# Weights of a two-layer network sent inside the attention block, and feature rows turned in two halves

## The chip, the core and the metric

The kernel runs as one program on one core of a Trainium2 chip. The metric is the time of one execution on the device in microseconds (us), and a kernel's time is the median of several executions. The core has five engines with a queue each: TensorE for matrix products (PE in the rows; its loading of the stationary operand, which runs beside the products, is PEld), VectorE (DVE), ScalarE (ACT), GpSimd (POOL), and SyncE (SP), which in this kernel issues nearly all transfers between the chip's memory and the core's on-chip memory. A queue runs in its own order, and engines meet by semaphores. The time before is 1840.38 us, the median of three executions (1838.41 to 1842.47).

## What is computed

A network of two layers over a graph of 1250 nodes with 768 features. Each layer adds a graph part and an attention part to its input, and then a part with experts. The change lies in the second layer, whose graph part is:

```python
h = gat_conv(x, src, dst, W1, a_src1, a_dst1, b1, HEADS)   # four heads of 64
h = relu(h)
h = gat_conv(h, src, dst, W2, a_src2, a_dst2, b2, 1)       # one head of 256
h = relu(h)
h = relu(h @ Wm1 + bm1)                                    # 256 to 256
return h @ Wm2 + bm2                                       # 256 to 768
```

Beside it the layer has a linear attention: `q`, `k` and `v` are products of the normalised input with `w_qkv`, and the result goes through `w_proj`. After both, every row goes to one of four experts by a small gate (`Wg`, `bg`).

## The kernel before, in words

The 1250 nodes are ten tiles of 125 rows. `program` runs one stage after another; a stage is a block in which each engine has its own list of instructions, and the next block starts when all engines have come to the end of this one. `k.recycle()` between stages is a short block of its own, in which GpSimd clears the semaphores of the stage that is over. On-chip buffers belong to a scope and are given back when it closes; a semaphore made by `lasting_sem` is not cleared by `recycle`.

The change touches three neighbouring stages. `front` makes the keys, values and first features of layer 1. `attention` (from line 2155) holds the queries and the projection of the attention part, interleaved by hand on TensorE with both layers of the graph part. Its buffer `mixer_W` (`W`, 128 x 6 x 768 floats) holds the key weights, then the query weights, then the projection's weights; the projection (`project`, line 2273) is its last reader, and each finished tile raises `projected`. The VectorE adds each projected tile to the rows (`add`, line 2486), which raises `added`.

The second graph layer runs in two parts (`parts = 2`) of five tiles of target rows each. After a part's ten products (line 2347), VectorE's `finish(q)` divides, adds the bias and takes the positive part for the part's five tiles (lines 2505 to 2511), and counts `tidy` up by two. At the end TensorE turns each of the ten tiles by two transposes (line 2366) into one of two PSUM banks, and ScalarE copies each to `GT` (line 2448), which is the input of the two-layer network. SyncE's list in `attention` ends with the loads of the second layer's arms (`g2.load_arms`).

`last_rows` (line 151) is the stage after it. There SyncE first loads the weights of the two-layer network (`Mlp.load`: `Wm1`, `bm1`, `Wm2`, `bm2`, the last spread over 125 partitions by two transfers), then the gate's weights and bias (`RowRouter.load`), then the first-layer weights of the four experts (`load_more`), and then stores rows as they come (`route.keep`). TensorE waits for all of the network's weights and runs its first layer (`up`, line 1154), with ScalarE storing its results, then its second layer tile by tile (`down`, line 1174), in turn with the gate's work. VectorE waits for the gate's transfers (`gate_vector`), then adds `bm2` to all ten tiles of rows (line 1184), and then adds each tile of the product (line 1187), takes statistics and normalises.

After `last_rows` come the four experts (`experts_layer`), which end the program.

Of the kernel before, what the change touches and what calls it, by code (L numbers as in the profile page):

```python
# [18 lines left out]
F32 = mybir.dt.float32  # L19
# [5 lines left out]
ALU = mybir.AluOpType  # L25
# [30 lines left out]
class Chain:  # L56


    def __init__(self, eng, sem, base=0):
        self.eng, self.sem, self.base, self.n = eng, sem, base, 0  # L60
# [51 lines left out]
def chunks_of(dram):  # L112
    return dram.rearrange("(k p) n -> p k n", p=128)
# [40 lines left out]
def last_rows(nc, k, mlp, route, load_more):  # L154

    with nc.Block() as block:
        @block.sync
        def _(sp):
            with nc.allow_non_contiguous_dma(reason="one bias value per partition"):
                mlp.load(sp)  # L160
                route.load(sp)
            load_more(sp)
            route.keep(sp)
            mlp.arrived(sp)

        @block.tensor
        def _(pe):
            mlp.up(pe)
            route.gate_tensor(pe)
            for t in range(NT):  # L170
                mlp.down(pe, t)
                if t >= 1:
                    route.turn(pe, t - 1)
                if t >= 2:
                    route.score(pe, t - 2)
                if t >= 3:
                    route.turn_back(pe, t - 3)
            route.turn(pe, NT - 1)
            route.score(pe, NT - 2)
            route.turn_back(pe, NT - 3)  # L180
            route.score(pe, NT - 1)
            route.turn_back(pe, NT - 2)
            route.turn_back(pe, NT - 1)

        @block.scalar
        def _(act):
            mlp.scalar(act)
            for t in range(NT):
                route.root(act, t)
                if t >= 1:  # L190
                    route.store(act, t - 1)
                if t >= 2:
                    route.copy(act, t - 2)
            route.store(act, NT - 1)
            route.copy(act, NT - 2)
            route.copy(act, NT - 1)

        @block.vector
        def _(dve):
            route.gate_vector(dve)  # L200
            for t in range(NT):
                mlp.vector(dve, t)
                route.statistics(dve, t)
                if t >= 3:
                    route.choose(dve, t - 3)
                route.normalise(dve, t)
            for t in range(NT - 3, NT):
                route.choose(dve, t)
            route.finish(dve)
# [914 lines left out]
class Mlp:  # L1124


    def __init__(self, nc, k, name, w1, b1, func, w2, b2, src, chunks, hidden, ctx):
        sb = lambda n, sh: ctx.enter_context(nc.sbuf_tensor(f"{name}_{n}", sh, F32))
        self.k, self.weights, self.func, self.src, self.chunks = k, (w1, b1, w2, b2), func, src, chunks
        self.loaded, self.made, self.stored, self.out, self.added, self.rested = (  # L1130
            k.sem(f"{name}_{s}") for s in ("loaded", "hidden", "stored", "out", "added", "rested"))
        self.outs = hidden // 128
        self.A, self.B = sb("w1", [128, chunks, hidden]), sb("w2", [128, self.outs, D])
        self.ba, self.bb, self.G = sb("b1", [128, self.outs]), sb("b2", [PT, D]), sb("h", [128, self.outs, N])

    def load(self, sp):
        w1, b1, w2, b2 = self.weights
        sp.dma_start(self.A[:], chunks_of(w1)).then_inc(self.loaded, 16)
        sp.dma_start(self.ba[:], b1.rearrange("(k p) -> p k", p=128)).then_inc(self.loaded, 16)
        sp.dma_start(self.B[:], chunks_of(w2)).then_inc(self.loaded, 16)  # L1140
        send(sp, self.bb, spread(b2, D), self.loaded)

    def arrived(self, sp):
# [34 lines left out]
    def vector(self, dve, t):  # L1178

        k = self.k  # L1180
        if t == 0:
            dve.wait_ge(self.loaded, 48 + BOTH)
            for i in range(NT):
                dve.tensor_tensor(k.X[:, i, :], k.X[:, i, :], self.bb[:], ALU.add).then_inc(self.rested, 1)
        dve.wait_ge(self.out, t + 1)
        dve.wait_ge(self.rested, t + 1)
        dve.tensor_tensor(halves(k.X[:, t, :]), pair_bank(k, t), halves(k.X[:, t, :]), ALU.add).then_inc(self.added, 1)
        dve.wait_ge(self.added, t + 1)
# [963 lines left out]
                                 op1=ALU.mult).then_inc(self.weights, 1)  # L2152


def attention(nc, k, a, hx, AS8, RUN, W, kvS, W2, GT):

# [20 lines left out]
    with ExitStack() as ctx:  # L2179
# [16 lines left out]
        with nc.Block() as block:  # L2196
            @block.sync
            def _(sp):
                with nc.allow_non_contiguous_dma(reason="one value per partition"):
                    for i, v in enumerate(("L1_mix_ln_out_g", "L1_mix_ln_out_b")):  # L2200
                        sp.dma_start(gc[:, i, :], a[v].rearrange("(k p) -> p k", p=128)).then_inc(affine, 16)
                    sp.dma_start(bc[:], a["L1_gnn_b1"].rearrange("(h p) -> p h", p=width)).then_inc(biases, 16)
                sp.dma_start(bb[:], spread(a["L1_gnn_b2"], HID)).then_inc(wide_bias, 16)
                row = sums[width:width + 1, :].rearrange("o (p c) -> o p c", c=NT)
                g1.write_rows(sp)
                g1.load_arms(sp, 0)
                g1.load_arms(sp, 1)
                for h in range(heads):
                    if h + 2 < heads:
                        g1.load_arms(sp, h + 2)  # L2210
                    if h == heads - 1:
                        sp.wait_ge(queries, NT)
                        sp.dma_start(W[:], chunks_of(a["L1_mix_w_proj"])).then_inc(proj_weights, 16)
                    sp.wait_ge(taken, h + 1)
                    sp.dma_start(RD[:], row).then_inc(cols, 16)
                    sp.wait_ge(inverted, 2 * h + 2)
                    inverse = k.inverse_rows[h:h + 1, :].rearrange("o n -> (o n)")
                    sp.dma_start(inverse.rearrange("(p c) -> p c", c=NT), RD[:]).then_inc(rows, 16)
                    sp.wait_ge(rows, 16 * (h + 1))
                    if h:  # L2220
                        sp.wait_ge(related, h)
                    sp.dma_start(tmp, spread(inverse, N, width)).then_inc(opened, 16)
                g2.write_rows(sp)
                g2.load_arms(sp, 0)

            @block.tensor
            def _(pe):
# [130 lines left out]
                            project(9, (v - 14) // 2)  # L2358
                for t in range(NT):
                    if t == 0:  # L2360
                        pe.wait_ge(tidy, 2 * parts)
                        pe.wait_ge(added, NT)
                    if t >= 2:
                        pe.wait_ge(row_kept, t - 1)
                    for c in range(2):
                        mm = pe.transpose(k.PS[:, 6 + t % 2, c * PT:(c + 1) * PT], G[:, t, c * 128:(c + 1) * 128],
                                          k.ident[0:PT, 0:PT])
                    mm.then_inc(row_turned, 1)
# [213 lines left out]
def program(nc, a, out):  # L2582
    with ExitStack() as ctx:
# [55 lines left out]
                gcn(nc, k, a, load_expert, route)  # L2639
            experts_layer(nc, k, "moe0", EXP0, 2, a["L0_ffn_b_fc"], a["L0_ffn_w_proj"], a["L0_ffn_b_proj"], W1, w1_loaded, None)  # L2640

        with nc.sbuf_tensor("GT", [128, 2, N], F32) as GT:
            with ExitStack() as c1:
                tile = lambda n, sh, d=F32: c1.enter_context(nc.sbuf_tensor(n, sh, d))
                k.FT, k.CT = tile("FT_layer1", [128, KD, N]), tile("CTb", [PT, NT, N], U16)
                hx, AS8 = tile("hx", [PT, NT, HEADS1, HID // HEADS1 + 1]), tile("AS8", [PT, NT, 2 * HEADS1])
                RUN, W = tile("RUN", [128, HEADS1, N]), tile("mixer_W", [128, KD, D])
                kvS, W2 = tile("kvS", [PT, D]), tile("gat2_W", [128, 2, HID + 2])
                front(nc, k, a, hx, AS8, RUN, W, kvS, W2, GT)
                attention(nc, k, a, hx, AS8, RUN, W, kvS, W2, GT)  # L2650
            k.recycle()
            with ExitStack() as c1:
                mlp = Mlp(nc, k, "gmlp", a["L1_gnn_Wm1"], a["L1_gnn_bm1"], ACT.Relu, a["L1_gnn_Wm2"], a["L1_gnn_bm2"],
                          GT, 2, HID, c1)
                route = RowRouter(nc, k, "moe1_rt", a["L1_ffn_Wg"], a["L1_ffn_bg"], EXP1, 1, False, c1)
                W1, w1_loaded = first_weights(last, "moe1", EXP1, "right")
                k.x_kept = k.lasting_sem("x_kept")
                last_rows(nc, k, mlp, route, lambda sp: load_experts(sp, a["L1_ffn_W1"], W1, w1_loaded, EXP1))
# [28 lines left out]
```

## Time and profile before

| what | us |
|---|---|
| median of three executions | 1840.38 |
| the profiled execution | 1841.84 |
| its span, first to last instruction | 1839.9 |
| what lies around the span | 1.9 |
| mean granted TensorE clock | 0.941 of full |

| engine | busy us | share of the span | instructions |
|---|---|---|---|
| PE (products) | 1598.2 | 87% | 6298 |
| DVE | 945.8 | 51% | 1871 |
| ACT | 661.4 | 36% | 1247 |
| POOL | 360.8 | 20% | 308 |

All times of rows are microseconds from the start of the span of the one profiled execution. The share of a whole span says little about one stage; the rows below are therefore read around the border of `attention` and `last_rows`, which lies at about 1612 us. A row of a wait names who waited, what it waited for, the microseconds in all, how often, and the longest. In a row of the timeline the first two numbers are start and duration, and brackets hold the idle time of that engine ahead of it and what ended it. SPq rows are SyncE issuing transfers; the transfers themselves run on.

### The profile page before, as it was taken

What the parts mean: (1) busy time and instruction counts of PE and PEld (TensorE: products, weight loads), DVE (VectorE), ACT (ScalarE), POOL (GpSimd) and SP (SyncE); (2) the same over time, 40 slices, a digit from 0 to 9 for tenths busy, and PEclk for the clock granted to TensorE, in tenths of its full rate; (3) what the DMA queues carried; (4) which work ended last, traced back from release to release, by engine and by line L of the source; (5) the groups of instructions that cost most, each with busy time, mean ns of one, the idle gap of its engine ahead of it and who ended that gap; (6) DMA issues with size and microseconds to landing.
All of it is one profiled execution on the core that took longest, in us unless ns stands there. A gap on an engine that the chain in (4) does not pass through costs nothing. (4 is left out here: it accounts for less than half of the span.)

```text
span 1839.9 us, 18864 instructions
## 1 busy us (share of the span) xinstructions
PE 1598.2 (87%) x6298; PEld 973.3 (53%) x6299; DVE 945.8 (51%) x1871; ACT 661.4 (36%) x1247; POOL 360.8 (20%) x308
## 2 busy tenths in 40 slices
PE   3989999599899999399999599996888899876798
PEld 2655555366565555266665356663444366644464
DVE  6745555799994222311111377654777554546122
ACT  2445554564331111011111234324888534322111
POOL 0577876000000000143443000000000000000453
PEclk9988999899999999599999799998999899988899
DMA  6210001200302332834442921012110100065564
GB/s 160 52 35 2 2 2 3 70 1 1 85 1 81 113 101 65 254 111 132 124 124 81 251 73 34 17 55 56 28 35 8 66 1 28 1 197 175 145 172 127
DMA packets 91316, 140.98 MB, mean 77 GB/s; under 512 B 49480, under 2 KB 61756, under 8 KB 90988
## 3 DMA queue, kind: packets, MB, share of 16 engines
q1 hardware_dynamic: 54758, 92.32, 17.4%
q0 software_dynamic: 34912, 47.66, 10.2%
q8 instruction: 44, 0.72, 0.2%
q10 hardware_dynamic: 1568, 0.01, 0.1%
q14 instruction: 34, 0.28, 0.0%
HBM read 109.35 MB, written 34.10 MB: 78 GB/s over the span
## 5 line engine op out<-in xcount | busy, mean ns | idle before, releaser
L1562 POOL DMA_INDIRECT moe_ring<-normal_rows,LT x40 | 48.5, 1212 | 1153.4 <-DVE LT L1505 1105.2
L272 POOL DMA_INDIRECT edge_list<-KEY,EPOS x160 | 195.1, 1219 | 116.1 <-DVE EPOS L1415 56.0
L1624 PE MATMUL PS<-moe_W,moe_ring 128*125 x480 | 166.6, 498 | 3.0 <-ACT moe_ring L1686 3.0
L1646 PE MATMUL PS<-moe_W,moe_ring 128*125 x480 | 161.6, 486 | 2.1 <-ACT moe_ring L1696 2.1
L341 PE MATMUL PS<-dst_hot,src_hot 125*125 125x500 bf16 (+1 forms) x630 | 124.1, 355 | 21.0 <-DVE dst_hot L469 21.0
L806 PE MATMUL PS<-XN_layer,gcn_block 125*125 125x384 f32 x400 | 135.1, 495 | 0.0
L2260 PE MATMUL PS<-attention_P,hx 125*65 125x500 f32 (+1 forms) x240 | 98.7, 556 | 34.7 <-DVE attention_P L2151 34.6
L1624 PEld LDWEIGHTS PS<-moe_W,moe_ring 128*125 128x125 f32 x480 | 89.0, 192 | 60.8 <-issue 8.8
L1744 DVE TENSOR_TENSOR moe_ring<-PS,moe_ring 125x768 f32<-125x768 f32 x40 | 38.3, 958 | 161.2 <-PE PS L1646 161.2
L1646 PEld LDWEIGHTS PS<-moe_W,moe_ring 128*125 128x125 f32 x480 | 87.0, 188 | 57.1 <-issue 2.6
L341 PEld LDWEIGHTS PS<-dst_hot,src_hot 125*125 125x125 bf16 x630 | 84.0, 143 | 61.8 <-DVE dst_hot L469 24.5
L469 DVE TENSOR_SCALAR dst_hot<-iota_nodes,edge_ends 125x1250 bf16<-125x1250 f16 x210 | 114.4, 545 | 0.0
L2149 DVE TENSOR_TENSOR attention_P<-attention_P,RUN 125x1250 f32<-125x1250 f32 (+1 forms) x60 | 74.1, 1235 | 65.6 <-ACT attention_P L2142 65.6
L1686 ACT ACTIVATE moe_ring<-PS 128x750 f32<-128x750 f32 x40 | 31.9, 797 | 198.9 <-PE PS L1613 198.9
L806 PEld LDWEIGHTS PS<-XN_layer,gcn_block 125*125 125x125 f32 x400 | 74.7, 190 | 52.0 <-issue 2.0
L1736 DVE COPY moe_ring<-PS 125x384 f32<-125x384 f32 x40 | 22.3, 558 | 145.0 <-PE PS L1624 145.0
L406 ACT ACTIVATE count_part<-PS 125x500 uint16<-125x500 f32 (+1 forms) x126 | 62.1, 524 | 73.0 <-PE PS L341 73.0
L2273 PE MATMUL PS<-mixer_W,FT_layer 128*125 128x384 f32 x240 | 82.8, 500 | 5.8 <-ACT FT_layer L2386 3.6
L2237 PE MATMUL PS<-mixer_W,FT_layer 128*125 128x384 f32 x240 | 84.0, 503 | 3.1 <-DVE attention_rows L2456 3.1
L1838 PE MATMUL PS<-mixer_W,FT_layer 128*125 128x384 f32 x240 | 81.7, 498 | 3.0 <-ACT FT_layer L1894 3.0
L1696 ACT ACTIVATE moe_ring<-PS,moe_bs 128x125 f32<-128x125 f32 x120 | 35.2, 364 | 136.7 <-PE PS L1634 136.7
L2260 PEld LDWEIGHTS PS<-attention_P,hx 125*65 125x65 f32 x240 | 33.5, 145 | 95.9 <-issue 66.7
(350 smaller groups left out, 2790.9 us busy)
## 6 DMA issues: line engine op xcount, KB each, us to landing
moe_W<-in_L_ffn_w_fc SPq DMA_DIRECT2D x8, 1152.0 KB, 7.6
moe_W<-in_L_ffn_w_proj SPq DMA_DIRECT2D x8, 1152.0 KB, 14.0
moe_W<-in_L_ffn_W SPq DMA_DIRECT2D x8, 1152.0 KB, 11.3
normal_rows<-moe_rt_Z SPq DMA_DIRECT2D x20, 336.0 KB
front_YG<-y_rows SPq DMA_DIRECT2D x10, 672.0 KB
attention_arms<-arms_rows SPq DMA_DIRECT2D x10, 546.9 KB
mixer_W<-in_L_mix_w_qkv SPq DMA_DIRECT2D x2, 2304.0 KB, 9.0
X<-in_x SPq DMA_DIRECT2D x5, 672.0 KB
```

The costliest lines, as they stand in the source:

```text
L272: pool.indirect_dma_start(out=k.edge_list, out_offset=bass.IndirectOffsetOnAxis(ap=k.EPOS[:, c:c + 1], axis=0), in_=k.KEY[:, c:c + 1], in_ ...
L341: mm = pe.matmul(bank(p, n), hs[:, s, :], hd[:, s, lo:lo + n], start=(c == 0), stop=(c == EPER - 1))
L406: act.activation(part[:, g % 2, lo:lo + n], bank(p, n), ACT.Copy).then_inc(kept, 1)
L469: dve.tensor_scalar(hd[:, s, :], iota[:], ends[:, 1, e:e + 1], None, ALU.is_equal).then_inc(hot, 1)
L806: mm = pe.matmul(k.PS[0:PT, 2 * (d % 2) + h, 0:HALF], block_of[:, d % 2, s, :], HS[:, s, h * HALF:(h + 1) * HALF], start=(s == 0), stop=(s ...
L1624: mm = pe.matmul(k.PS[0:PT, 2 + j % 2, 0:F0], XT[:, c, :], W1[:, bass.ds(e, 1), c, :].rearrange("p o n -> p (o n)"), start=(c == 0), stop= ...
L1646: mm = pe.matmul(k.PS[0:PT, 5 + h, 0:HALF], GT[:, c, :], W2[:, bass.ds(e, 1), c, h * HALF:(h + 1) * HALF].rearrange("p o n -> p (o n)"), s ...
L1838: mm = pe.matmul(k.PS[0:PT, bank + h, 0:HALF], k.FT[:, c, t * PT:(t + 1) * PT], weights[:, c, h * HALF:(h + 1) * HALF], start=(c == 0), st ...
L2149: dve.tensor_tensor(p, p, self.P2[:, u % 2, 0:n], ALU.max).then_inc(self.larger, 1)
L2237: mm = pe.matmul(k.PS[0:PT, PAIR + h, 0:HALF], k.FT[:, c, q * PT:(q + 1) * PT], W[:, c, h * HALF:(h + 1) * HALF], start=(c == 0), stop=(c ...
L2260: mm = pe.matmul(ACC[:, b, 0:n], hx[:, t, h, :], P1[:, u % 3, lo:lo + n], start=(t == 0), stop=(t == NT - 1))
L2273: mm = pe.matmul(k.PS[0:PT, 6 + h, 0:HALF], k.FT[:, c, t * PT:(t + 1) * PT], W[:, c, h * HALF:(h + 1) * HALF], start=(c == 0), stop=(c == ...
```

## The change

`Mlp` no longer has buffers of its own for its weights. It gets a room, which is `mixer_W`, whose scope is widened to take in `last_rows`. Its loads are issued by SyncE at the end of its list in `attention`, behind a wait for the tenth projected tile, and no longer at the head of `last_rows`; the semaphore of the loads is a lasting one. The order of the loads becomes `Wm1`, `Wm2`, `bm1`, `bm2`. The hidden features and the other semaphores of `Mlp` are made where they were, by `open`. TensorE's turning of rows no longer waits for both parts ahead of tile 0: it waits for the first part (`tidy` at 2) ahead of tile 0 and for the second (`tidy` at 4) ahead of tile 5. The wait for all ten `added` stays ahead of tile 0.

```diff
@@ last_rows, SyncE
             with nc.allow_non_contiguous_dma(reason="one bias value per partition"):
-                mlp.load(sp)
                 route.load(sp)
@@ class Mlp
-    def __init__(self, nc, k, name, w1, b1, func, w2, b2, src, chunks, hidden, ctx):
...
+    def __init__(self, k, name, w1, b1, func, w2, b2, src, chunks, hidden, room):
...
+        self.loaded = k.lasting_sem(f"{name}_loaded")
...
+        first, second = chunks * hidden, self.outs * D
+        self.A = room[:, 0:first].rearrange("p (c f) -> p c f", c=chunks)
+        self.B = room[:, first:first + second].rearrange("p (c d) -> p c d", c=self.outs)
+        self.bb = room[0:PT, first + second:first + second + D]
+        self.ba = room[:, first + second + D:first + second + D + self.outs]
+
+    def open(self, nc, ctx):
...
     def load(self, sp):
         w1, b1, w2, b2 = self.weights
-        sp.dma_start(self.A[:], chunks_of(w1)).then_inc(self.loaded, 16)
-        sp.dma_start(self.ba[:], b1.rearrange("(k p) -> p k", p=128)).then_inc(self.loaded, 16)
-        sp.dma_start(self.B[:], chunks_of(w2)).then_inc(self.loaded, 16)
+        sp.dma_start(self.A, chunks_of(w1)).then_inc(self.loaded, 16)
+        sp.dma_start(self.B, chunks_of(w2)).then_inc(self.loaded, 16)
+        sp.dma_start(self.ba, b1.rearrange("(k p) -> p k", p=128)).then_inc(self.loaded, 16)
         send(sp, self.bb, spread(b2, D), self.loaded)
@@ attention, SyncE
                 g2.load_arms(sp, 0)
+                sp.wait_ge(projected, NT)
+                with nc.allow_non_contiguous_dma(reason="one bias value per partition"):
+                    mlp.load(sp)
@@ attention, TensorE
                 for t in range(NT):
                     if t == 0:
-                        pe.wait_ge(tidy, 2 * parts)
                         pe.wait_ge(added, NT)
+                    if t % nt == 0:
+                        pe.wait_ge(tidy, 2 * (t // nt + 1))
                     if t >= 2:
                         pe.wait_ge(row_kept, t - 1)
@@ program
-        with nc.sbuf_tensor("GT", [128, 2, N], F32) as GT:
+        with nc.sbuf_tensor("GT", [128, 2, N], F32) as GT, nc.sbuf_tensor("mixer_W", [128, KD, D], F32) as W:
+            mlp = Mlp(k, "gmlp", a["L1_gnn_Wm1"], a["L1_gnn_bm1"], ACT.Relu, a["L1_gnn_Wm2"], a["L1_gnn_bm2"],
+                      GT, 2, HID, W[:].rearrange("p c d -> p (c d)"))
...
-                RUN, W = tile("RUN", [128, HEADS1, N]), tile("mixer_W", [128, KD, D])
+                RUN = tile("RUN", [128, HEADS1, N])
...
+                mlp.open(nc, c1)
```

## Rows read from the trace of the kernel before

**Rows 1.** Waits from 1600 to 1640: who, for what, us in total, times, longest.

```profile
ACT GT L2448 <- PE PS L2366: 16.0, 5, 14.6
PE PS L1154 <- DMA gmlp_b<-in_L_gnn_bm: 11.3, 1, 11.3
DVE X L1184 <- DMA moe_rt_bg<-in_L_ffn_bg: 11.0, 1, 11.0
```

**Rows 2.** Chain that ended last, its first piece: start, us, what.

```profile
1689.87 0.04 issue
```

**Rows 3.** Timeline of the end of the attention block.

```profile
1594.09 6.67 PE L2347 MATMUL PS<-hx,attention_P 125*125 125x257 f32 x30
1594.29 0.96 DVE L2486 TENSOR_TENSOR X<-PS,X 125x768 f32<-125x768 f32 x1 [1.37 <-PE PS L2273]
1600.79 0.17 DVE L2505 TENSOR_SCALAR attention_RD<-PS 125x5 f32<-125x5 f32 x1 [5.54 <-PE PS L2347]
...
1604.27 0.83 DVE L2511 TENSOR_SCALAR attention_arms<-attention_arms 125x1280 f32<-125x1280 f32 x1
...
1605.15 5.70 PE L2366 MATMUL PS<-ident,attention_arms 125*128 125x125 f32 x20 [4.39 <-DVE attention_arms L2511]
...
1608.16 0.80 ACT L2448 ACTIVATE GT<-PS 128x250 f32<-128x250 f32 x2 [0.35 <-PE PS L2366]
...
1610.46 0.80 ACT L2448 ACTIVATE GT<-PS 128x250 f32<-128x250 f32 x2 [0.35 <-PE PS L2366]
```

**Rows 4.** Timeline of the start of the stage after it.

```profile
1612.65 0.40 SPq L1138 DMA_DIRECT2D gmlp_w<-in_L_gnn_Wm  x1
1612.75 0.12 DVE L1245 MEMSET moe_rt_LG<- 125x80 f32 x1 [7.66 <-PEq L88]
...
1614.12 0.91 SPq L105 DMA_DIRECT2D gmlp_b<-in_L_gnn_bm  x2
1615.07 0.38 SPq L1217 DMA_DIRECT2D moe_rt_G<-in_L_ffn_Wg  x1
1615.84 0.65 SPq L1219 DMA_DIRECT2D moe_rt_bg<-in_L_ffn_bg  x1
1616.56 8.91 SPq L1510 DMA_DIRECT2D moe_W<-in_L_ffn_W  x4
...
1622.11 11.70 PE L1154 MATMUL PS<-GT,gmlp_w 128*128 128x500 f32 x24 [11.27 <-DMA gmlp_b<-in_L_gnn_bm]
...
1623.90 8.78 DVE L1184 TENSOR_TENSOR X<-X,gmlp_b 125x768 f32<-125x768 f32 x10 [11.03 <-DMA moe_rt_bg<-in_L_ffn_bg]
...
1637.32 0.96 DVE L1187 TENSOR_TENSOR X<-PS,X 125x768 f32<-125x768 f32 x1 [4.64 <-PE PS L1174]
```

**Rows 5.** Timeline, SyncE: first store of rows.

```profile
1640.84 0.78 SPq L105 DMA_DIRECT2D x_rows<-X  x2
```

**Rows 6.** Stretches: us; busy PE, PEld, DVE, ACT, POOL; PEclk, DMA share, GB/s.

```profile
1622.10:1628.00 5.90, 5.89 (x8) 2.52 (x9) 4.10 (x5) 0.68 (x1) 0.00 (x0) 0.51 1.02 349
1628.00:1634.40 6.40, 5.81 (x18) 2.94 (x16) 4.67 (x6) 3.04 (x6) 0.00 (x0) 1.00 0.93 327
```

**Rows 7.** Stretches, same columns: two other restarts of TensorE.

```profile
1464.00:1467.50 3.50, 3.50 (x7) 1.91 (x6) 0.00 (x0) 0.00 (x0) 0.00 (x0) 0.51 0.29 91
...
1715.00:1720.00 5.00, 4.47 (x7) 2.47 (x8) 0.00 (x0) 0.29 (x1) 0.96 (x1) 0.50 0.64 143
```

**Rows 8.** Timeline: where TensorE starts in these two.

```profile
1461.87 4.81 PE L2273 MATMUL PS<-mixer_W,FT_layer 128*125 128x384 f32 x7 [3.57 <-ACT FT_layer L2386]
...
1715.53 6.35 PE L1624 MATMUL PS<-moe_W,moe_ring 128*125 x12 [1.08 <-ACT moe_ring L1686]
```

**Rows 9.** DMA issues: out<-in engine op xcount, KB each, us from issue to landing.

```profile
open_W<-in_L_gnn_W SPq DMA_DIRECT2D x1, 2304.0 KB, 20.4
...
mixer_W<-in_L_mix_w_proj SPq DMA_DIRECT2D x1, 2304.0 KB, 8.5
...
attention_gc<-in_L_mix_ln_out_g SPq DMA_DIRECT2D x1, 3.0 KB, 2.6
```

More of the change, by code:

```diff
@@ L1124 @@
 class Mlp:
-    def __init__(self, nc, k, name, w1, b1, func, w2, b2, src, chunks, hidden, ctx):
[L1128 to L1131, printed above, removed]
-        self.outs = hidden // 128
-        self.A, self.B = sb("w1", [128, chunks, hidden]), sb("w2", [128, self.outs, D])
-        self.ba, self.bb, self.G = sb("b1", [128, self.outs]), sb("b2", [PT, D]), sb("h", [128, self.outs, N])
+    def __init__(self, k, name, w1, b1, func, w2, b2, src, chunks, hidden, room):
+        self.k, self.name, self.weights, self.func, self.src, self.chunks = k, name, (w1, b1, w2, b2), func, src, chunks
+        self.loaded = k.lasting_sem(f"{name}_loaded")
+        self.outs = hidden // 128
+        first, second = chunks * hidden, self.outs * D
[4 more added lines that the diff above has]
+    def open(self, nc, ctx):
+        self.made, self.stored, self.out, self.added, self.rested = (
+            self.k.sem(f"{self.name}_{s}") for s in ("hidden", "stored", "out", "added", "rested"))
+        self.G = ctx.enter_context(nc.sbuf_tensor(f"{self.name}_h", [128, self.outs, N], F32))
     def load(self, sp):
         w1, b1, w2, b2 = self.weights
-        sp.dma_start(self.A[:], chunks_of(w1)).then_inc(self.loaded, 16)
-        sp.dma_start(self.ba[:], b1.rearrange("(k p) -> p k", p=128)).then_inc(self.loaded, 16)
-        sp.dma_start(self.B[:], chunks_of(w2)).then_inc(self.loaded, 16)
+        sp.dma_start(self.A, chunks_of(w1)).then_inc(self.loaded, 16)
+        sp.dma_start(self.B, chunks_of(w2)).then_inc(self.loaded, 16)
+        sp.dma_start(self.ba, b1.rearrange("(k p) -> p k", p=128)).then_inc(self.loaded, 16)
         send(sp, self.bb, spread(b2, D), self.loaded)
@@ L1183, in vector @@
             for i in range(NT):
-                dve.tensor_tensor(k.X[:, i, :], k.X[:, i, :], self.bb[:], ALU.add).then_inc(self.rested, 1)
+                dve.tensor_tensor(k.X[:, i, :], k.X[:, i, :], self.bb, ALU.add).then_inc(self.rested, 1)
         dve.wait_ge(self.out, t + 1)
@@ L2152, in weigh, with attention @@
                                  op1=ALU.mult).then_inc(self.weights, 1)
-def attention(nc, k, a, hx, AS8, RUN, W, kvS, W2, GT):
+def attention(nc, k, a, hx, AS8, RUN, W, kvS, W2, GT, mlp):
     heads, width = HEADS1, HID // HEADS1
@@ L2646, in program @@
                 hx, AS8 = tile("hx", [PT, NT, HEADS1, HID // HEADS1 + 1]), tile("AS8", [PT, NT, 2 * HEADS1])
-                RUN, W = tile("RUN", [128, HEADS1, N]), tile("mixer_W", [128, KD, D])
+                RUN = tile("RUN", [128, HEADS1, N])
                 kvS, W2 = tile("kvS", [PT, D]), tile("gat2_W", [128, 2, HID + 2])
                 front(nc, k, a, hx, AS8, RUN, W, kvS, W2, GT)
-                attention(nc, k, a, hx, AS8, RUN, W, kvS, W2, GT)
+                attention(nc, k, a, hx, AS8, RUN, W, kvS, W2, GT, mlp)
             k.recycle()
             with ExitStack() as c1:
-                mlp = Mlp(nc, k, "gmlp", a["L1_gnn_Wm1"], a["L1_gnn_bm1"], ACT.Relu, a["L1_gnn_Wm2"], a["L1_gnn_bm2"],
-                          GT, 2, HID, c1)
+                mlp.open(nc, c1)
                 route = RowRouter(nc, k, "moe1_rt", a["L1_ffn_Wg"], a["L1_ffn_bg"], EXP1, 1, False, c1)
```

## The prediction

> **What bounds the kernel now.** Over the whole span TensorE is busy for 87%, but the change touches one border between two stages, so I read that border. The list of waits from 1600 to 1640 comes first [rows 1]: ScalarE waits up to 14.6 us for the turned rows, TensorE 11.3 us for the network's weights, VectorE 11.0 us for the gate's bias. All three engines stand still at the same time, so this is no average over hidden waits. The timeline gives the order [rows 3, 4]. The last products of the second graph layer end at 1594.09 + 6.67 = 1600.76. Then VectorE alone works, the five steps of `finish(1)`, from 1600.79 to 1604.27 + 0.83 = 1605.10. Then TensorE and ScalarE turn ten tiles, from 1605.15 to 1610.46 + 0.80 = 1611.26. The two short closings of blocks bring the next stage's first instruction to 1612.75. SyncE issues the network's loads from 1612.65, and TensorE stands until 1622.11. The chain of waits, which is followed back from the end, starts only at 1689.87 [rows 2], so it says nothing of this stretch; but all engines pass the closing of `last_rows` just before that time, so what arrives earlier at that closing ends the program earlier.
>
> **The change, part by part.**
>
> *Turning by halves.* Tiles 0 to 4 need `finish(0)`, long over, and all ten `added`; the tenth add starts at 1594.29 and takes 0.96 [rows 3]. So TensorE can turn them from 1600.76, right behind its products, and ScalarE is idle then. What five tiles cost is read from the ten: the fifth tile is the first of the pair of copies at 1608.16, so it is done at 1608.16 + 0.40 = 1608.56, which is 3.41 us after the start at 1605.15. From 1600.76 five tiles take until 1604.2, inside `finish(1)`, which ends at 1605.10 and hides them with 0.9 us to spare; without that cover they would cost those 3.41 us again. The other five start at 1605.15 as before and end at 1608.56 in place of 1611.26: 2.70 us gained. The new wait ahead of tile 5 holds nothing on TensorE but the rest of the turning.
>
> *The loads.* SyncE has nothing left in `attention` after the arms, so its wait for the tenth projected tile delays no other issue; it opens when the tenth add can start, at 1594.29 at the latest [rows 3]. The five transfers took 1612.65 to 1615.03 to issue [rows 4]; so the last is issued at about 1596.7. In the trace they had all landed by 1622.11, that is 9.46 us after the first issue, with the gate's and the experts' loads already behind them. The same from 1594.29 gives 1603.75. They are needed when the next stage opens: ScalarE's last copy at 1608.56, plus the 1.49 us that the closing took (1611.26 to 1612.75), gives 1610.05. So 6.3 us of cover, with no other load in flight. For the bounds, one transfer of 2304 KB, more than these five bring, landed 8.5 us after its issue, and the slowest landing of a row here took 20.4 us, behind others [rows 9]; from 1596.7 that would be 1617.1. I take the first. That the loads' semaphore is no longer cleared, that the buffers lie elsewhere and that `bm1` goes third costs no instruction on a path; I put it at 0, within 0.1 us either way of the 1.49 us closing.
>
> *Together.* `up` starts at 1610.05 in place of 1622.11: 12.06 us earlier, 2.70 by the turning and 9.36 by the loads.
>
> *What is late next.* VectorE must have added `bm2` to all ten tiles before it can take the first tile of `down`. Before, that first add stood at 1637.32 and waited 4.64 us for TensorE [rows 4]; now TensorE would let it go at 1637.32 - 12.06 = 1625.26. The ten adds take 8.78 us and start when the gate's bias has landed. That load now stands at the head of SyncE's list: the stage's first issue comes at 1612.65 - 2.70 = 1609.95, the bias's own 0.77 us later (the distance of 1615.07 and 1615.84), at 1610.72. The nearest small load alone in its queue landed in 2.6 us [rows 9], so adds run from 1613.3 to 1622.1 and hide, with 3.2 us to spare. The other end is what the same load took in this trace, 1623.90 - 1615.84 = 8.06 us, behind the network's weights: adds to 1627.6, and 2.3 us of the gain are gone. I take 2.6 us, as nothing is ahead of it now. The Trainium skill, in "DMA: Bandwidth & Descriptors" under "Queues, rings and completion order", says that each transfer engine takes a queue's descriptors in the order of its ring; by that the experts' weights, issued behind the bias, could not hold it up, and the short figure stands. That page's order agrees with the 8.06 us behind a megabyte of weights; no row shows the small load with the experts' weights alone behind it.
>
> *The experts' weights* move ahead with the rest, and by the 2.42 us (1612.65 to 1615.07) that the five issues no longer take in this stage. Their issue (8.91 us) ended at 1625.47, 15 us ahead of the first store of rows at 1640.84 [rows 4, 5]; the stores move by the same 12 us, so the distance grows. Nothing is gained or lost.
>
> *The clock.* `up` began at the low level, 1.2 GHz: 0.51 of full from 1622.10 to 1628.00, then 1.00 [rows 6]. So some 5.8 us went at half speed, a loss of 2.9 us. TensorE had stood for 11.27 us before, after sparse turning. Now it turns sparsely, stands about 0.9 us, turns, stands 1.5 us. The price lies between 0 (same low stretch) and 2.9 us gained (none). Two other restarts behind sparse work: one began at 1461.87 and was still low to about 1467.5, 5.6 us; another began at 1715.53 and was low to about 1720, 4.5 us [rows 7, 8]. Their mean, 5.05 us in place of 5.8, gives (5.8 - 5.05) / 2 = 0.4 us. I take that, as both come closer to sparse turning than a TensorE that never stands.
>
> *Sum.* 12.06 + 0.4 = 12.5 us. The profiled execution's own time, 1841.84 (span 1839.9 and 1.9 around it), becomes 1829.3. That execution lies 1.46 us above the median of 1840.38, within the spread of the three; the forecast is put against the median: 1840.38 - 12.5 = 1827.9 us.
>
> **The rivals.**
>
> *B, the clock stays at 2.4 GHz.* Turning now goes on right behind the products, so TensorE has no long standstill. For it: the stretch that stood idle is cut from 4.4 and 11.3 us to about 0.9 and 1.5. Against it: transposes are thin work, and the clock stayed at 0.51 here after six microseconds of them [rows 3, 6]. Price: 2.9 us in `up`, and up to two gaps of 0.35 us in the second half's turning: 12.06 + 2.9 + 0.7 = 15.7 us, 1824.7. More can't come, as VectorE's adds would then end at 1622.1 - 0.7 = 1621.4, and TensorE's first tile at 1637.32 - 15.7 = 1621.6.
>
> *C, VectorE becomes the bound.* If the bias takes 8.06 us to land again, because the experts' weights crowd it, the gain falls to 12.06 - 2.3 = 9.7 us: 1830.7. For it: the measured 8.06; against it: then a megabyte was ahead. It decides from a landing of 5.7 us (8.78 us of adds up to 1625.26, from 1610.72).
>
> *D, the change only half does what it says.* The loads land late, at the 1617.1 of the slowest row: `up` starts 5.0 us earlier, 1835.4. If they waited until the next stage, 2.7 us would be left: 1837.7, which a measurement can't tell from no change. Against it: the cover of 6.3 us.
>
> *E, slower.* The block's closing waits until SyncE's transfers have landed, and these take very long. No row shows a block closing over a transfer in flight, so the wait itself can't be excluded; with landing at 1603.75 it costs nothing. It turns into a loss only if the last lands later than 1622.11 - 1.49 = 1620.6, that is 23.9 us after its issue; from there each microsecond costs one. At twice the slowest row (40.8 us, 1637.5) the kernel would be 16.9 us slower, 1857. Against it: the slowest row is 20.4 us, with other loads ahead.
>
> **How the numbers follow.** A measurement of this kernel tells about 0.2%, 3.7 us, from no change. The forecast, gains of 11.5 to 13.5 us: 0.57. B, up to 15.7: 0.22. C: 0.11. D: 0.07, of which 0.03 lies within 0.2%. E: 0.03, of which 0.01 ends within 0.2%. So faster 0.57 + 0.22 + 0.11 + 0.04 = 0.94, same 0.04, slower 0.02. The range takes in the forecast, B and C: from 1824.7 to 1830.7, with 0.1 of the closing on the high side 1830.8; it holds 0.90 of the cases and leaves the rest for the spread of medians.
>
> **What would show it.** In the changed kernel's timeline: ten transposes between 1600.8 and 1605 and ten after; ScalarE's last copy near 1608.6; the network's loads issued by SyncE from 1594.3, no wait of line 1154 for a transfer, and `up` starting near 1610.05; the adds of line 1184 starting near 1613.3, and the first add of line 1187 near 1625, ended by TensorE. If VectorE goes from line 1184 to 1187 without a wait, C or B holds; the granted clock of `up`'s first microseconds tells these two apart. The distance from there to the end should be as before, 1839.9 - 1637.3 = 202.6 us. It would be wrong if that distance grew, or if `up` still waited for a transfer.

## The result

The changed kernel takes 1825.28 us in the median of four executions (1824.89 to 1828.27), beside 1840.95 us for the kernel before: 15.67 us less, a ratio of 0.9925 with a 95% interval from 0.9908 to 0.9942. The forecast was 1827.9 with a range from 1824.7 to 1830.8. Two later comparisons, told below, gave 11.67 and 9.29 us less; the mean of the three differences of medians is 12.2 us.

The profiled execution of the changed kernel took 1828.27 us with a span of 1826.4, 13.5 us less than the span of before. Line numbers have moved: the turning is line 2376 (before 2366), its copy 2458 (2448), `up` 1160 (1154), the adds of the second bias 1190 (1184), the first add of a product's tile 1193 (1187).

The waits of the changed kernel from 1590 to 1640, in the columns of [rows 1]:

```profile
ACT GT L2458 <- PE PS L2376: 13.7, 6, 9.8
...
DVE X L1190 <- DMA moe_rt_bg<-in_L_ffn_bg: 4.4, 1, 4.4
DVE X L1193 <- PE PS L1180: 2.7, 2, 1.5
...
PE PS L2376 <- DVE attention_arms L2521: 2.4, 1, 2.4
...
PE PS L1160 <- PEq L88: 1.9, 1, 1.9
```

TensorE's 11.3 us for the network's weights are gone; `up` waits 1.9 us for TensorE's own sequencer (PEq) to pass the closing of the block, and for nothing else. VectorE's wait for the gate's bias fell from 11.0 to 4.4 us. The timeline of the changed kernel, which answers to [rows 3, 4]:

```profile
1593.64 6.67 PE L2356 MATMUL PS<-hx,attention_P 125*125 125x257 f32 x30
1593.84 0.40 SPq L1144 DMA_DIRECT2D mixer_W<-in_L_gnn_Wm  x1
...
1600.14 0.59 PE L2376 MATMUL PS<-ident,attention_arms 125*128 125x125 f32 x4
...
1602.37 0.38 ACT L2458 ACTIVATE GT<-PS 128x250 f32<-128x250 f32 x1 [0.25 <-PE PS L2376]
1603.82 0.83 DVE L2521 TENSOR_SCALAR attention_arms<-attention_arms 125x1280 f32<-125x1280 f32 x1
...
1604.70 2.98 PE L2376 MATMUL PS<-ident,attention_arms 125*128 125x125 f32 x10 [2.37 <-DVE attention_arms L2521]
...
1607.72 0.38 ACT L2458 ACTIVATE GT<-PS 128x250 f32<-128x250 f32 x1 [0.35 <-PE PS L2376]
...
1609.54 11.09 PE L1160 MATMUL PS<-GT,mixer_W 128*128 128x500 f32 x24 [1.86 <-PEq L88]
...
1610.27 0.26 SPq L1225 DMA_DIRECT2D moe_rt_bg<-in_L_ffn_bg  x1
...
1610.58 5.63 SPq L1516 DMA_DIRECT2D moe_W<-in_L_ffn_W  x4
...
1614.10 8.78 DVE L1190 TENSOR_TENSOR X<-X,mixer_W 125x768 f32<-125x768 f32 x10 [4.39 <-DMA moe_rt_bg<-in_L_ffn_bg]
...
1624.13 0.96 DVE L1193 TENSOR_TENSOR X<-PS,X 125x768 f32<-125x768 f32 x1 [1.26 <-PE PS L1180]
```

Ten transposes lie inside `finish(1)` and ten behind it. The last copy ends at 1608.10, 3.45 us behind the end of `finish(1)` at 1604.65, where it was 6.16 us before. `up` starts 1.44 us behind that copy. The first add of a product's tile still ends its wait by TensorE, with 1.26 us in place of 4.64. The clock, as stretches in the columns of [rows 6]:

```profile
1609.50:1614.00 4.50, 4.46 (x6) 2.01 (x7) 0.12 (x1) 0.68 (x1) 0.00 (x0) 0.50 0.52 64
1614.00:1620.60 6.60, 6.60 (x20) 3.29 (x18) 6.50 (x8) 2.50 (x4) 0.00 (x0) 0.99 1.03 365
```

The first 4.5 us of `up` ran at 1.2 GHz, where it was 5.8 us before. Transfers end with the loads, as the last two numbers of these stretches show (share of the transfer engines, GB/s):

```profile
1599.00:1600.00 1.00, 1.00 (x7) 0.85 (x6) 0.00 (x0) 0.00 (x0) 0.00 (x0) 1.00 0.50 141
1600.00:1601.00 1.00, 0.74 (x7) 0.43 (x5) 0.59 (x3) 0.44 (x2) 0.00 (x0) 1.00 0.00 0
```

So the network's weights had landed by 1600.0, at most 6.2 us behind their first issue at 1593.84 and 9.5 us ahead of `up`. The chain of waits now starts at 1676.68 [rows 2 had 1689.87], 13.2 us earlier:

```profile
1676.68 0.04 issue
```

The last product of the second graph layer, from which all of this follows, ended at 1600.31 here and at 1600.76 before. Of the change's instructions only the five issues of loads come ahead of it, and the last thirty products take 6.67 us with them in flight as without. So traces are compared by the distance from there. "Border" in this table is the time from the end of that product to the first add of a product's tile, "rest" from there to the end of the span.

| kernel (its trace) | product ends | border | rest |
|---|---|---|---|
| before | 1600.76 | 36.56 | 202.6 |
| before, second trace | 1602.63 | 34.30 | 201.4 |
| turning by halves alone | 1600.84 | 31.09 | 201.7 |
| loads alone | 1601.31 | 26.65 | 202.2 |
| changed | 1600.31 | 23.82 | 202.3 |
| changed, second trace | 1597.33 | 23.60 | 201.5 |
| changed, third trace | 1598.84 | 23.21 | 201.7 |
| gate's bias behind the experts' weights | 1599.78 | 33.58 | 204.3 |
| gate's bias alone | 1600.14 | 23.58 | 201.9 |
| adds ahead of the gate's bias | 1599.97 | 23.67 | 201.8 |
| idle products | 1600.28 | 21.58 | 200.9 |
| idle products, adds ahead | 1598.95 | 20.91 | 201.4 |
| the same, second trace | 1600.46 | 20.89 | 201.8 |
| a transfer over the closing | 1598.45 | 23.61 | 202.2 |

### The profile page after: what moved, and what is told of

It reads as the page before. It is cut to its first block and busy times, and to the rows that moved or that the text cites. A ratio compares the mean times of both kernels' runs of the same rounds, so it can differ in the third digit from the quotient of the medians.

```text
span 1826.4 us, 18865 instructions
## 1 busy us (share of the span) xinstructions
PE 1596.5 (87%) x6298; PEld 973.7 (53%) x6299; DVE 946.0 (52%) x1871; ACT 660.8 (36%) x1247; POOL 360.8 (20%) x308
```

## The experiments

**The changed kernel again**, with no edit.

> The changed kernel once more, beside the kernel before on the same chip. Theory 1 (the sum of the prediction, 12.06 us by the two edits and some tenths by the clock): 12 to 13.5 us less than the kernel before, as the profiled spans differ (1839.9 to 1826.4, 13.5 us). Theory 2 (the first comparison's 15.7 us is the size, and something outside the border of the two stages gives the rest): again 15 us or more, and stretches away from the border differ. In the trace, both: first add of line 1193 about 13 us earlier than in the kernel before.

Measured: 1827.36 us beside 1839.03, a ratio of 0.994 (0.9923 to 0.9958), 11.67 us less. The border is 23.60 us. The interval, 7.7 to 14.2 us, holds theory 1's 12 to 13.5, though 11.67 itself lies just under it, and leaves out 15 us, which did not come again. A third comparison came later.

> The changed kernel a third time, to pool its gain over the kernel before and to stand beside the next kernel on one chip. Theory 1 (some 12 to 13.5 us, the first comparison's 15.7 us being the spread of its few executions): the interval holds 12.5 us. Rival (15.7 us is the size): about 15 us or more.

Measured: 1827.48 beside 1836.77, 0.9956 (0.9943 to 0.997), 9.29 us less. This interval ends short of 12.5 us (0.9932), so theory 1 did not hold in this comparison, and the rival still less. The first interval reached from 10.7 to 16.9; the three together lie around 12.5.

**Each edit alone.** The turning by halves in the kernel before:

```diff
-                        pe.wait_ge(tidy, 2 * parts)
                         pe.wait_ge(added, NT)
+                    if t % nt == 0:
+                        pe.wait_ge(tidy, 2 * (t // nt + 1))
```

> The kernel before with the turning by halves alone; the loads stay where they were. Theory 1 (the two edits add up): the last copy of turned rows about 2.7 us earlier than in the kernel before (3.0 at the higher clock), everything behind it moved by as much, the loads still waited for: 2.7 us faster, about 0.15%. Rival (TensorE's wait for the loads absorbs what the turning gains): no change, 0 us. Rival (copies of ScalarE beside VectorE's reading of PSUM slow finish(1)): finish(1) longer than 4.31 us.

Measured: 1835.91 beside 1839.03, 0.9984 (0.9972 to 0.9997), 3.12 us less. From its timeline:

```profile
1605.23 2.98 PE L2367 MATMUL PS<-ident,attention_arms 125*128 125x125 f32 x10 [2.38 <-DVE attention_arms L2512]
...
1610.02 0.40 SPq L1138 DMA_DIRECT2D gmlp_w<-in_L_gnn_Wm  x1
...
1617.77 10.66 PE L1154 MATMUL PS<-GT,gmlp_w 128*128 128x500 f32 x24 [9.56 <-DMA gmlp_b<-in_L_gnn_bm]
```

The last copy ends 7.78 us behind the last product, where it was 10.50: the 2.72 us of the sum. `finish(1)` takes 4.31 us as before, so the copies beside it cost VectorE nothing. The wait for the loads did not absorb the gain, since SyncE issues them only when the block has closed. But the border is shorter by 5.5 us, not 2.7: `up` starts 7.75 us behind the first issue of the loads, where the first trace of before has 9.46, and takes 10.66 us in place of 11.70. The last experiment shows that both vary without any edit.

The loads alone, with the one wait of before:

```diff
                     if t == 0:
+                        pe.wait_ge(tidy, 2 * parts)
                         pe.wait_ge(added, NT)
-                    if t % nt == 0:
-                        pe.wait_ge(tidy, 2 * (t // nt + 1))
```

> The changed kernel with the turning of before: one wait for both parts ahead of tile 0. Theory 1: 9.4 us faster than the kernel before, and 2.7 to 3 us slower than the changed kernel; up starts 1.5 us behind ScalarE's last copy, with no wait for a transfer. Rival (the loads' gain needs the turning, since they would land late): up waits for a transfer, gain well under 9 us.

Measured: 1829.51 beside 1839.03, 0.9947 (0.9929 to 0.9966), 9.5 us less. `up` waits for the closing only:

```profile
1611.01 0.80 ACT L2457 ACTIVATE GT<-PS 128x250 f32<-128x250 f32 x2 [0.35 <-PE PS L2375]
...
1613.25 11.20 PE L1160 MATMUL PS<-GT,mixer_W 128*128 128x500 f32 x24 [1.86 <-PEq L88]
```

It starts 1.44 us behind the last copy. The border is 26.65 us, 3.1 us longer than the mean of the changed kernel's three traces (23.54); the median is 2.15 us above the changed kernel's of the same comparison. The two edits add up as far as the medians can tell: 3.12 and 9.52 us make 12.64, beside 11.67 for both.

**Where VectorE becomes the bound.** The experts' weights ahead of the gate's:

```diff
+            load_more(sp)
             with nc.allow_non_contiguous_dma(reason="one bias value per partition"):
                 route.load(sp)
-            load_more(sp)
```

> The changed kernel with one exchange: SyncE issues the experts' weights (4608 KB) ahead of the gate's weights and bias, so that the bias lands behind them. Theory 1 (VectorE becomes the bound once the bias lands over some 5 us after its place in the changed kernel, rival C of the prediction): the bias lands about 13 us later, the ten adds run from about 1625 to 1634, the first add of line 1193 follows without a wait, some 9 to 10 us later than in the changed kernel, and the whole is 9 to 10 us slower than it. Rival (small transfers are not held by a queue's earlier ones): the bias lands about 4 us after its issue, and the loss is the 5.6 us of the experts' issue at most, less the 1.3 us that VectorE had to spare.

Measured: 1839.65 beside 1839.03, 1.0006 (0.9993 to 1.0019), 12.3 us more than the changed kernel on the same chip: this one exchange gives back the whole gain. The expectation was 9 to 10 us.

```profile
1615.94 3.71 SPq L1225 DMA_DIRECT2D moe_rt_bg<-in_L_ffn_bg  x1
1624.66 8.77 DVE L1190 TENSOR_TENSOR X<-X,mixer_W 125x768 f32<-125x768 f32 x10 [16.03 <-DMA moe_rt_bg<-in_L_ffn_bg]
1624.68 8.03 PE L1180 MATMUL PS<-mixer_W,gmlp_h 128*125 128x384 f32 x16 [5.20 <-DMA moe_rt_bg<-in_L_ffn_bg]
1633.36 0.95 DVE L1193 TENSOR_TENSOR X<-PS,X 125x768 f32<-125x768 f32 x1
```

The bias lands 8.7 us behind its issue, the adds run to 1633.4, and the first add of a product's tile follows without a wait: VectorE bounds, and the border is 10 us longer than the changed kernel's. The third line shows what the prediction had not seen: TensorE waits too, as `gate_tensor` stands ahead of `down` in its list. The rest is 2.5 us longer than the mean of the changed kernel's three (201.8), which with the 10 us at the border accounts for the 12.3 us. In TensorE's wait its clock fell again, and once more from about 1637, which may be the reason of the longer rest; this was not tested alone. The stretches of this kernel:

```profile
1625.00:1630.00 5.00, 5.00 (x9) 2.56 (x9) 5.00 (x7) 0.00 (x0) 0.00 (x0) 0.50 0.00 0
1630.00:1635.00 5.00, 2.71 (x9) 1.28 (x7) 4.97 (x7) 0.00 (x0) 0.00 (x0) 1.00 0.00 0
1635.00:1640.00 5.00, 3.10 (x9) 2.31 (x10) 4.10 (x10) 1.25 (x3) 0.00 (x0) 0.68 0.43 131
```

**What the gate's bias takes.** The experts' weights held back until TensorE has finished two products of `up`:

```diff
                 route.load(sp)
+            sp.wait_ge(mlp.made, 2)
             load_more(sp)
```

> The changed kernel with the issue of the experts' weights held back until TensorE has made two products of up, some 6 us into the stage, so that the gate's weights and bias have the queue alone. Theory A (in the changed kernel the experts' weights behind them crowd them, hence 3.83 us from the bias's issue to VectorE's start in place of the 2.6 us estimated): VectorE starts 2.6 us behind the issue. Theory B (the time is that of the many small pieces of the gate's weights just ahead of the bias): still about 3.8 us. Otherwise as the changed kernel: VectorE has over 1 us to spare, so no change of the whole.

Measured: 1827.39 us in one execution. The bias and VectorE's start in its timeline:

```profile
1610.09 0.26 SPq L1226 DMA_DIRECT2D moe_rt_bg<-in_L_ffn_bg  x1
1612.62 6.17 DVE L1191 TENSOR_TENSOR X<-X,mixer_W 125x768 f32<-125x768 f32 x7 [3.10 <-DMA moe_rt_bg<-in_L_ffn_bg]
```

That is 2.53 us from issue to start, where the changed kernel's three traces have 3.83, 3.95 and 3.78. Theory A holds, by one trace against three: with the large transfers issued behind it the small one lands 1.3 us later. VectorE's slack grows to 2.33 us, and the border stays (23.58).

**VectorE's adds ahead of its wait for the gate's bias.** The ten adds become a method `rest`, called first:

```diff
         def _(dve):
+            mlp.rest(dve)
             route.gate_vector(dve)
```

> The changed kernel with VectorE's ten adds of the network's second bias ahead of its wait for the gate's bias. Theory 1 (in the changed kernel VectorE has 1.3 us to spare and is not the bound): adds start when the stage opens, 4.4 us earlier, the first add of line 1193's kind still waits for TensorE: no change against the changed kernel, within 0.5 us. Rival (VectorE bounds in the executions in which the clock rises early): 1 us or more faster in the median.

Measured: 1827.9 beside 1838.87, 0.9944 (0.9926 to 0.9962), 10.97 us less than the kernel before, and a border of 23.67. No gain, so VectorE is not the bound in the changed kernel.

**What the clock costs.** Products whose results nobody reads, in the turning; `keep_busy(n, calls)` issues `calls` of them, each of `n` columns:

```diff
+                    if t == nt:
+                        keep_busy(250, 5)
                     if t % nt == 0:
                         pe.wait_ge(tidy, 2 * (t // nt + 1))
...
                     mm.then_inc(row_turned, 1)
+                    keep_busy(125, 2 if t == NT - 1 else 1)
```

> The changed kernel with idle products added on TensorE between the turnings (five of 250 columns while it waits for the second part, one of 125 columns behind each tile, two behind the last), written to an unused bank. Theory 1 (the clock fell because TensorE did too little between the products and the next stage; at 2.4 GHz throughout up takes 2.2 us less, the second half of the turning 0.8 us less): granted clock 1.00 through the border; the next stage opens 0.8 us earlier; VectorE's adds then end behind TensorE's first tile, so 1.3 us of the 2.2 can be had: about 2 us faster than the changed kernel. Rival (these products delay the closing): up starts later than 1609.5. Rival (the clock falls in spite of them): up as in the changed kernel, no gain.

Measured: 1825.47 beside 1838.87, 0.9932 (0.9907 to 0.9956), 13.4 us less than the kernel before; the six executions spread from 1819.19 to 1833.05, so the border tells more than the median. Two stretches and three lines of the timeline of this kernel:

```profile
1600.30:1608.80 8.50, 7.04 (x53) 6.32 (x51) 4.16 (x5) 3.81 (x10) 0.00 (x0) 1.00 0.00 0
1608.80:1617.60 8.80, 8.80 (x24) 4.32 (x24) 4.56 (x7) 3.18 (x5) 0.00 (x0) 1.00 0.76 218
```

```profile
1608.78 8.83 PE L1160 MATMUL PS<-GT,mixer_W 128*128 128x500 f32 x24 [1.43 <-PEq L88]
...
1613.16 8.78 DVE L1190 TENSOR_TENSOR X<-X,mixer_W 125x768 f32<-125x768 f32 x10 [4.21 <-DMA moe_rt_bg<-in_L_ffn_bg]
...
1621.86 0.95 DVE L1193 TENSOR_TENSOR X<-PS,X 125x768 f32<-125x768 f32 x1
```

The clock stays at 2.4 GHz through the border, `up` takes 8.83 us in place of 11.09, and the stage opens 8.50 us behind the last product in place of 9.23. Now VectorE goes from the adds to the product's tile without a wait: it is the bound. The border is 2.0 us shorter than the mean of the changed kernel's traces, as expected. With the adds moved ahead as well:

> Both: the idle products and the adds ahead of the wait for the gate's bias. Theory 1 (with the clock up VectorE's adds are the next bound, as the prediction's rival B has it): the whole 0.8 + 2.2 = 3.0 us are had, 1 us more than with the idle products alone, and the first add of a product's tile waits for TensorE. Rival (VectorE was not the bound even then): the same as with the idle products alone.

Measured: 1824.84 beside 1838.87, 0.9927 (0.991 to 0.9945), 14.0 us less, with a border of 20.91 us, 0.7 us less than with the idle products alone. That is 3.06 us under the kernel with the adds alone (1827.9, same comparison), whose border was the changed kernel's. Once more, beside the changed kernel on one chip:

> Idle products and adds ahead of the gate's bias, once more, beside the changed kernel on the same chip. Theory 1 (the trace of the first such run: the first add of a product's tile 20.9 us behind the last product of the second graph layer, against 23.8 and 23.6 us in the changed kernel): 2.7 to 2.9 us faster than the changed kernel in the median. Rival (the gain at the border is given back by a later fall of the clock): no difference from the changed kernel.

Measured: 1826.98, 0.9949 (0.9935 to 0.9963), beside 1827.48 and 0.9956 for the changed kernel. The trace has the 2.6 us at the border again (20.89), and the rest is not longer (201.8); the medians differ by 0.5 us only, within their intervals, where 2.7 to 2.9 was expected. The rival's reason, a gain given back by a later fall of the clock, is not in the trace: the rest is as long as the changed kernel's of that comparison (201.7). Between these two traces, the border is 2.3 us shorter, but the last product of the second graph layer ended 1.6 us later (1600.46 and 1598.84), which the edits behind it do not explain. Whether this kernel beats the changed one is not settled.

**Does a closing wait for transfers?** A load of 895 KB shortly ahead of the closing, awaited only at the end of the next stage:

```diff
                     mlp.load(sp)
+                sp.wait_ge(row_kept, 8)
+                sp.dma_start(mlp.spare, a["L1_mix_w_qkv"][0:128, 0:1790]).then_inc(mlp.spared, 16)
```

> The changed kernel with one transfer more: when ScalarE has copied eight of the ten turned tiles, SyncE issues a load of 895 KB into the free part of the same room, and waits for it only at the end of the next stage. Prediction's rival E (a block's closing waits until transfers in flight have landed): the next stage opens when it has landed, 4 to 6 us after its issue at about 1607, so about 1612, some 2 to 3 us later than in the changed kernel. Theory 1 (a closing does not wait for transfers): the stage opens 1.5 us behind ScalarE's last copy as before, at about 1609.5, with the transfer in flight; only the gate's bias behind it lands later.

Measured: 1826.19 us in one execution. The DMA issues of this kernel, with the time to landing, then its timeline, then a stretch:

```profile
mixer_W<-in_L_mix_w_qkv SPq DMA_DIRECT2D x1, 895.0 KB, 4.6
```

```profile
1605.11 0.35 SPq L2238 DMA_DIRECT2D mixer_W<-in_L_mix_w_qkv  x1
...
1605.86 0.38 ACT L2463 ACTIVATE GT<-PS 128x250 f32<-128x250 f32 x1 [0.35 <-PE PS L2381]
1607.63 0.50 PEld L1163 LDWEIGHTS PS<-GT,mixer_W 128*128 128x128 f32 x2 [2.20 <-issue]
```

```profile
1607.66:1609.00 1.34, 1.34 (x2) 0.81 (x3) 0.12 (x1) 0.00 (x0) 0.00 (x0) 0.50 0.93 380
```

The load lands at 1605.11 + 4.6 = 1609.7. The next stage runs from 1607.66, 1.42 us behind the last copy as ever, with transfers busy for 93% just then. This closing did not wait for the load.

**The kernel before, a second trace**, with no edit.

> The kernel before in a second profiled execution. In its first trace the network's loads let TensorE go 9.46 us after their first issue, in the kernel with the turning alone, which has the same loads at the same place, 7.75 us. Theory 1 (landing differs by 1 to 2 us from one execution to the next, so the sum worked out from one trace has that much spread, and the pooled gain of some 11 us is not against it): up starts 7.5 to 9 us after the first issue, and the first add of line 1187 comes 34.5 to 36 us behind the last product of the second graph layer (36.56 in the first trace). Rival (9.46 us is what these loads take, and the pooled gain is below the border's for another reason): 9.4 us and 36.5 us again.

Measured: 1840.15 us in one execution.

```profile
1614.53 0.40 SPq L1138 DMA_DIRECT2D gmlp_w<-in_L_gnn_Wm  x1
...
1622.94 10.49 PE L1154 MATMUL PS<-GT,gmlp_w 128*128 128x500 f32 x24 [10.22 <-DMA gmlp_b<-in_L_gnn_bm]
```

`up` starts 8.41 us behind the first issue, and takes 10.49 us in place of 11.70 because the clock was low for some 3.3 us only. The border is 34.30 us. So the border of the kernel before varies by over 2 us between two executions, in the landing and in the clock; the changed kernel's three lie within 0.6 us.

## Why the prediction held, and where it missed

The size. The two traces of before have a mean border of 35.4 us, the three of the changed kernel 23.5: 11.9 us, beside 12.2 for the mean of the three comparisons and 12.5 forecast. The first comparison's 15.7 is rival B's figure, but its one trace shows the low clock of the forecast and not B's, and the later comparisons did not repeat it; so I take the 3 us beyond the forecast for spread between executions, not for B. No single comparison here fixes the size better than some 3 us.

*Turning by halves*: 2.70 us in the sum, 2.72 in the trace of that edit alone. The first half was mis-sized in the safe direction: it took 2.6 us (1600.14 to 1602.75), not 3.41, because I read its price from a stretch at the low clock; it was over 1.9 us ahead of `finish(1)`.

*The loads*: 9.36 us in the sum, 9.5 between the medians with that edit alone. The weights landed within 6.2 us of their first issue, not the 9.46 taken, so the cover was 9.5 us and not 6.3. Rival D fell: `up` waits for no transfer. Rival E fell by experiment, as the closing did not wait for the load in flight. There is luck in the term: it rests on the 9.46 us of one trace, and the second trace of before, with 8.41, would have given 8.3 us.

*The clock*: the step held in its kind. It fell to 1.2 GHz in spite of the turning, and `up` began low, for 4.5 us in place of the 5.05 taken. The term's size, 0.4 us, is not shown: `up` took 11.70 and 10.49 us in the two traces of before, 11.09, 10.87 and 11.08 in the changed kernel's three, so the means differ by 0.1 us only. Rival B did not come by itself; made by hand, it shortened the border by 2.0 us, and by 2.6 when VectorE's adds were taken out of the way. B had 3.2 us more than the forecast and the adds still just hidden; in fact they bounded.

*VectorE's slack*: this step missed. The bias was to land 2.6 us behind its issue and leave 3.2 us to spare; it took 3.83 and left 1.26. The 2.6 was right for a small load alone (2.53 measured), but I let transfers issued behind it count for nothing, which is 1.2 us of the miss. The other 0.7 us went because the first tile of `down` could be taken 23.82 us behind the last product and not 24.50 (1625.26 - 1600.76): I worked out the slack without the gain of the clock, and `up` took 0.61 us less than before (11.09 and 11.70). The rule that I drew on there, from the Trainium skill, "DMA: Bandwidth & Descriptors", "Queues, rings and completion order", is that each transfer engine consumes a queue's descriptors in the order of its ring, and the same sentence goes on that a later one may finish its write before an earlier one. That later transfers can't delay an earlier one was my own conclusion from the first half; it does not follow, and the measurement decides: 3.83 against 2.53 us. By what way they delay it, no run here shows. The forecast survived because 1.26 us were left. I also overlooked that TensorE itself waits for the gate's loads ahead of `down`, which the exchange of loads brought out (5.2 us).

## What to carry to other kernels

When a stage opens with loads that all engines wait for, look for a buffer whose last reader is done in the stage before, and issue them there: here the cover was the tail of the stage and the closing of the block, and the whole wait went. When such a wait goes, the order of the small loads behind it can become what counts: the gate's bias behind the experts' weights gave back all of the gain. A sum made from one trace carries that trace's luck: a second trace of the same kernel moved one stretch by over 2 us.

## What was not expected of the hardware

A small load of 2 KB, issued 0.3 us ahead of four of 1152 KB on the same queue, landed 1.3 us later than when they were held back (3.83 and 2.53 us). The turning in two halves did not keep the clock, though TensorE never stood for more than 2.4 us in it. Stretches of the changed kernel:

```profile
1601.00:1602.00 1.00, 0.80 (x5) 0.50 (x6) 1.00 (x1) 0.75 (x3) 0.00 (x0) 1.00 0.00 0
1602.00:1603.00 1.00, 0.33 (x2) 0.09 (x2) 0.97 (x2) 0.49 (x2) 0.00 (x0) 1.00 0.00 0
1603.00:1604.00 1.00, 0.00 (x0) 0.00 (x0) 0.97 (x2) 0.00 (x0) 0.00 (x0) 0.93 0.08 16
1604.00:1605.00 1.00, 0.30 (x2) 0.30 (x3) 0.65 (x1) 0.00 (x0) 0.00 (x0) 0.50 0.00 0
```

Ten transposes run from 1600.14 to 1602.32, then TensorE waits for `finish(1)`, and at about 1603.9 its clock falls to 0.50, still in that wait. In the third trace of the changed kernel it outlasted the wait and fell 6.3 us behind the last product, in the second ten. With idle products between the transposes and in the wait it stayed at 1.00; which of the two places needed them was not separated. The end of the last product of the second graph layer, ahead of which no kernel here differs but by the five issues of loads, lay between 1597.3 and 1602.6 us in the fourteen traces; what moves it was not tried.
